# All value projections of sixteen heads made in the front block and kept in device memory

## The chip, the cores and the metric

The kernel runs on one core of one Trainium2 chip. A core has TensorE (matmuls and transposes), VectorE, ScalarE, GpSimd and SyncE (SP, which only issues transfers here), each with its own queue of instructions, worked off in order; semaphores join them. The profile calls them PE (its weight loads PEld), DVE, ACT, POOL and SP. The metric is the device time of one launch in microseconds, lower is better.

## The reference

Two transformer blocks on x of [2, 1024, 256], float32. The change lies in the first one:

```python
xn  = layernorm(x)
q, k, v = (einsum('bpd,hde->bphe', xn, W) + b for each of W_Q, W_K, W_V)   # 16 heads of 128
q, k = rotary(q), rotary(k)
s   = einsum('bqhd,bkhd->bhqk', q, k) / sqrt(128);  s = where(causal, s, 0)
m   = max(|s|); sgn = sign(s)
w   = sgn * exp(sgn * s - m);  w = w / (sum(|w|) + 1e-6)
z   = einsum('bkhd,bhqk->bqhd', v, w);  attn = einsum('bqhd,hdm->bqm', z, W_O) + b_O
gate, up = xn @ lut[gate_idx].T, xn @ lut[up_idx].T        # 688 wide, a table of 16 numbers
ffn = (silu(gate) * up) @ lut[down_idx].T
x   = x + attn + ffn
```

The value projection is the line with W_V: for each head, 2048 tokens by 256 by 128. A second block (gated attention and a ternary feed-forward) follows; the change doesn't touch it.

## The kernel before

Three blocks of code run behind one another, with a barrier between them: `front_block`, `heads_block`, `back_block`. Nearly every product is made in three parts (`split_products`, L77 to L79): an operand is split into a rounded upper half (`_hi`) and a remainder (`_lo`), and hi x hi, hi x lo and lo x hi are added up in PSUM. ScalarE makes the upper halves, VectorE or GpSimd the lower ones.

**Front.** x is loaded in four groups of 512 tokens. VectorE makes the statistics of all four and normalises them, TensorE transposes them (L382) into `xt_hi` and `xt_lo`, features on partitions. The weights of the feed-forward are decoded from indices in 12 pieces: VectorE takes the four bits (L292), ScalarE makes six and GpSimd two of eight candidates (L207, L248), VectorE selects with seven predicated copies (L362), ScalarE and GpSimd make the halves (L231, L271). From piece 5 on, the hidden layer of the first token group is worked between the pieces (`hidden(0, m - FIRST)`); the other three groups follow after the decode. For a group, TensorE makes 6 gate and up products and then the down products (L400 to L402) into the PSUM tile `down`, which VectorE adds to `acc` (L337).

**Heads.** A unit is one head of one batch, 1024 tokens: 32 units. Each engine has a written order of operations for a slot, in which the unit u is at its scores, u + 1 at its projections and u - 1 at its product with the values and its output; the loop runs over slots. TensorE has four PSUM banks for all but the scores, handed out in the order of `JOBS`; `take_bank` waits until the job four places before has been read. For a unit, TensorE makes K0, Q0, K1, Q1 (the projections of keys and queries in two halves of tokens), which VectorE rotates (`rotate`, L850, L853), GpSimd sums (`rotation_sum`, L777), ScalarE and GpSimd split (`qk_upper` L670, `qk_lower` L787). The fourth rotation waits until GpSimd has split the second. Scores of 128 queries j = 0 to 7 against (j + 1) x 128 keys go to two PSUM tiles; then come sign (ScalarE L640), mask (GpSimd L762), magnitudes and maximum (VectorE L824), negate (VectorE L834), exp (ScalarE L649), the multiply (GpSimd L770), transposes (TensorE L974), their copy `weights_t` (VectorE L873), and the sum of magnitudes `total` (ScalarE L658).

For the values, TensorE projects V0 and V1 with features on partitions, ScalarE copies them with the bias to `vt` (L681), TensorE transposes them in two sets of four (`values_transpose`, L1003), and ScalarE copies them to `v` (L692), tokens on partitions. `value_product` (L991) then makes z from `v` and `wt`, ScalarE and VectorE split z (`z_upper` L703, `z_lower` L892), `output` (L1017 to L1019) makes the contribution to the result and `add_out` (L906) adds it.

SP loads the weights of a head ahead, `load_qkv` in odd and `load_o` in even slots. The order of TensorE's slot shows where the values stand:

```python
transposes(0, 1); score(0, 5); value_product(-1, 1, 1); score(0, 6); transposes(0, 2)
project(1, V0); transposes(0, 3); output(-1, 0); score(0, 7); output(-1, 1)
transposes(0, 4); values_transpose(1, 0); project(1, V1); score(1, 0); transposes(0, 5)
output(-1, 2); transposes(0, 6); score(1, 1); values_transpose(1, 1); output(-1, 3)
```

## Time and profile before

| | |
|---|---|
| time, median of 3 runs (lowest to highest) | 1374.12 us (1373.16 to 1374.39) |
| the profiled execution: its time, its span | 1373.98 us, 1371.7 us |
| TensorE busy | 1227.6 us, 89% |
| VectorE busy | 1060.7 us, 77% |
| GpSimd busy | 983.3 us, 72% |
| ScalarE busy | 842.1 us, 61% |
| mean granted clock of TensorE | 0.956 |
| read and written in device memory | 17.30 MB, 2.10 MB |

The span runs from the first to the last instruction of the profiled execution. Busy times are unions over the span; a share is a mean over stages that have different limits. The granted clock is a share of 2.4 GHz; the two levels are 1.2 and 2.4 GHz, so a value between them is a mean over time. An idle time is put down to the event that ended it.

### The profile page before, as it was taken

How to read it: one execution, taken by the hardware profiler on the slowest of the kernel's cores; microseconds unless marked ns; L12 is line 12 of the kernel's file. 1: busy time of each engine (PE TensorE's matmuls, PEld its weight loads, DVE VectorE, ACT ScalarE, POOL GpSimd, SP SyncE). 2: the span in 40 equal slices, each digit the busy share in tenths (PEclk: the TensorE clock that was granted, in tenths of full speed). 3: DMA queues.
4: the chain of work that ended last, by engine and by line, in shares of the span. 5: the costliest groups of instructions: out<-in, count | busy, mean ns of one | idle time of the engine just before them, and what ended most of it. 6: DMA issues, size and time to landing. Idle time of an engine off the chain costs nothing. (4 is left out here: it accounts for less than half of the span.)

```text
span 1371.7 us, 20965 instructions
## 1 busy us (share of the span) xinstructions
PE 1227.6 (89%) x6466; PEld 979.6 (71%) x6466; DVE 1060.7 (77%) x2384; ACT 842.1 (61%) x1692; POOL 983.3 (72%) x930
## 2 busy tenths in 40 slices
PE   1257987899999999999999999999999999856976
PEld 1136875687878777788777778787877778635876
DVE  5984215789888888888888888888888888658633
ACT  2663323777777676777777677777767677725421
POOL 2563325988888888888888888888888887616442
PEclk9977997999999999999999999999999999978788
DMA  5000000000000000000000000000000000020001
GB/s 179 0 1 1 0 1 12 17 1 17 1 17 1 17 16 1 17 1 16 1 16 15 3 17 1 16 1 16 1 16 16 2 5 1 1 96 1 1 16 46
DMA packets 11740, 20.74 MB, mean 15 GB/s; under 512 B 1392, under 2 KB 8048, under 8 KB 11632
## 3 DMA queue, kind: packets, MB, share of 16 engines
q1 hardware_dynamic: 11056, 17.14, 3.9%
q10 hardware_dynamic: 576, 2.26, 0.4%
q8 instruction: 55, 0.90, 0.3%
q14 instruction: 53, 0.43, 0.1%
HBM read 17.30 MB, written 2.10 MB: 14 GB/s over the span
## 5 line engine op out<-in xcount | busy, mean ns | idle before, releaser
L770 POOL TENSOR_TENSOR a_g<-a_g,a_e 128x128 f32<-128x128 f32 (+7 forms) x256 | 365.2, 1427 | 52.2 <-ACT a_e L649 50.3
L640 ACT ACTIVATE a_g<-a_scores 128x128 f32<-128x128 f32 (+7 forms) x256 | 166.0, 649 | 174.5 <-PE a_scores L79 123.6
L991 PE MATMUL a_bank<-a_wt,a_v 128*128 128x512 f32 (+3 forms) x768 | 266.4, 490 | 2.3 <-DVE a_wt L873 1.3
L649 ACT ACTIVATE a_e<-a_e,a_nmax 128x128 f32<-128x128 f32 (+7 forms) x256 | 197.2, 770 | 88.1 <-DVE a_nmax L834 88.1
L873 DVE COPY a_wt<-a_bank 128x512 f32<-128x512 f32 (+3 forms) x384 | 208.9, 551 | 21.8 <-PE a_bank L974 18.4
L991 PEld LDWEIGHTS a_bank<-a_wt,a_v 128*128 128x128 f32 x768 | 139.7, 191 | 101.2 <-issue 80.8
L824 DVE CUSTOM_DVE_ANT_0 a_e<-a_scores,a_g 128x128 f32<-128x128 f32 (+7 forms) x256 | 189.9, 751 | 11.1 <-POOL a_g L762 6.4
L853 DVE SCALAR_TENSOR_TENSOR a_rot_b<-a_bank,a_bias,a_sin 64x512 f32<-64x512 f32 x256 | 192.1, 750 | 3.7
L974 PE MATMUL a_bank<-ident,a_g 128*128 128x128 f32 x1152 | 184.9, 274 | 6.9 <-DVE a_z_lo L892 3.3
L777 POOL TENSOR_TENSOR a_rot_a<-a_rot_a,a_rot_b 128x512 f32<-128x512 f32 x128 | 164.8, 1287 | 24.5 <-DVE a_rot_b L853 24.5
L762 POOL TENSOR_TENSOR a_g<-a_g,a_tri 128x128 f32<-128x128 f32 x256 | 117.5, 459 | 84.9 <-ACT a_g L640 83.9
L77 PE MATMUL a_bank<-xt_hi,a_w_hi 128*128 128x512 f32 x384 | 167.8, 437 | 11.2 <-DVE a_rot_b L853 7.6
L658 ACT ACTIVATE a_e<-a_g 128x128 f32<-128x128 f32 (+7 forms) x256 | 172.7, 675 | 1.1 <-POOL a_g L770 1.1
L974 PEld LDWEIGHTS a_bank<-ident,a_g 128*128 128x128 f32 x1152 | 139.9, 140 | 36.8 <-issue 27.3
L787 POOL TENSOR_TENSOR a_qk_lo<-a_rot_a,a_qk_hi 128x512 fp32r<-128x512 f32 x128 | 164.9, 1289 | 0.7 <-ACT a_qk_hi L670 0.7
L79 PE MATMUL a_bank<-xt_hi,a_w_lo 128*128 128x512 f32 x384 | 154.4, 402 | 0.0
L78 PE MATMUL a_bank<-xt_lo,a_w_hi 128*128 128x512 f32 x384 | 153.8, 401 | 0.0
L850 DVE SCALAR_TENSOR_TENSOR a_rot_a<-a_bank,a_bias,a_cos 128x512 f32<-128x512 f32 x128 | 95.7, 747 | 59.1 <-POOL a_qk_lo L787 42.3
L77 PE MATMUL a_scores<-a_qk_hi 128*128 128x512 f32 (+3 forms) x384 | 138.6, 361 | 1.9 <-DVE a_top L824 1.4
L79 PE MATMUL a_scores<-a_qk_hi,a_qk_lo 128*128 128x512 f32 (+3 forms) x384 | 133.2, 347 | 0.0
L78 PE MATMUL a_scores<-a_qk_lo,a_qk_hi 128*128 128x512 f32 (+3 forms) x384 | 132.8, 346 | 0.0
L906 DVE SCALAR_TENSOR_TENSOR acc<-a_bank,a_rec,acc 128x256 f32<-128x256 f32 x256 | 111.8, 479 | 20.2 <-PE a_bank L1019 19.3
(194 smaller groups left out, 2493.7 us busy)
## 6 DMA issues: line engine op xcount, KB each, us to landing
a_raw<-in_w_qkv SPq DMA_DIRECT2D x16, 385.5 KB, 3.0
acc<-in_x SPq DMA_DIRECT2D x4, 512.0 KB, 12.1
a_raw_o<-in_w_o SPq DMA_DIRECT2D x16, 128.0 KB, 3.0
out<-acc SPq DMA_DIRECT2D x8, 256.0 KB, 2.2
f_idx<-in_idx ACTq DMA_DIRECT2D x2, 688.0 KB, 6.7
f_idx<-in_idx ACTq DMA_DIRECT2D x1, 768.0 KB, 9.8
b_w_in<-in_w_in SPq DMA_DIRECT2D x1, 768.0 KB, 4.4
b_w_raw<-in_w_fc SPq DMA_DIRECT2D x1, 640.0 KB, 7.1
```

What stands on the lines that cost most here:

```text
L77: pe.matmul(out, whi, xhi, start=(i == 0), stop=False, **flags)
L78: pe.matmul(out, whi, xlo, start=False, stop=False, **flags)
L79: last = pe.matmul(out, wlo, xhi, start=False, stop=(i == n - 1), **flags)
L640: act.activation(g[:, j % 4, 0:(j + 1) * P], scores[j % 2][:, 0:(j + 1) * P], ACT.Sign).then_inc(sign_done, 1)
L649: act.activation(r, r, ACT.Exp, bias=nmax[:, w.batch, t:t + 1], scale=1.0).then_inc(exp_done, 1)
L658: act.activation(e[:, t % 4, 0:(t + 1) * P], g[:, t % 4, 0:(t + 1) * P], ACT.Abs, accum_out=den[:, w.batch, t:t + 1]).then_inc(sum_done, 1)
L770: pool.tensor_tensor(a, a, e[:, t % 4, 0:(t + 1) * P], ALU.mult).then_inc(mult_done, 1)
L824: dve.tensor_tensor_reduce(e[:, j % 4, 0:(j + 1) * P], scores[j % 2][:, 0:(j + 1) * P], g[:, j % 4, 0:(j + 1) * P], SCALE, 0.0, ALU.mult, ...
L853: last = dve.scalar_tensor_tensor(out=rot_b[b:b + 64, m % 2, :], in0=ps[a:a + 64, :], scalar=bias[a:a + 64, mat:mat + 1], in1=sin[a:a + 64 ...
L873: dve.tensor_copy(wt[half][:, a:b, col:col + P], src).then_inc(wt_done, 1)
L974: last = pe.transpose(bank[:, (k - a) * P:(k - a + 1) * P], g[:, t % 4, k * P:(k + 1) * P], ident[:, :])
L991: last = pe.matmul(bank[:, a:CH], v[:, w.batch, k, :], wt[c][:, k, a:CH], start=(k == 0), stop=(k == 4 * c + 3))
```

## The change

The values of all heads are projected in the front block. For four heads at a time (q = 0 to 3) and 128 tokens at a time, TensorE makes [128 tokens, 512 = 4 heads x 128] from `xt` (stationary) and the value weights (moving), with the bias as a matmul of 64 rows, mostly zeros, against ones: 64 products `values(n)` into the four banks of `down`. ScalarE copies each to `v_out`, SP stores it in `v_scr` in device memory. The products run from before the decode and through it, five to a piece; the hidden layer of the first group now comes after the decode with the others. SP loads the value weights and, element by element, their bias ahead of each q. The order of statistics, normalisation and transposes is rearranged so that products can begin before all groups are ready. In the heads block the projections V0 and V1, their copies, their transposes and the weight halves for them are gone from all queues, and SP loads `v` of a unit from `v_scr`.

```diff
         def _(sp):
-            sp.dma_start(lut_sb[:, :], lut[0, :].partition_broadcast(P)).then_inc(lut_in, 16)
             x_v = x.rearrange("(g t p) d -> g p t d", p=P, t=TG)
-            for g in range(G):
+
+            def load_values(q):
+
+                wait(sp, wvlo_done, q)
+                for i in range(4):
+                    sp.dma_start(raw_v[:, :, i * DH:(i + 1) * DH],
+                                 w_qkv[4 * q + i, :, MV:MV + KT * DH].rearrange("p (k n) -> p k n", k=KT)
+                                 ).then_inc(rawv_in, 16)
+                wait(sp, vb_done, q)
+                sp.wait_ge(zeroed, 1)
+                for row in (0, 32):
+                    sp.dma_start(vb_raw[row:row + 1, :], w_qkv[4 * q:4 * q + 4, :, MV + KT * DH + 2]
+                                 .rearrange("h n -> (h n)").unsqueeze(0),
+                                 allow_slow_non_contiguous=True).then_inc(vbraw_in, 16)
+
+            sp.dma_start(acc[:, 0:TG, :], x_v[0]).then_inc(x_in[0], 16)
+            sp.dma_start(acc[:, TG:2 * TG, :], x_v[1]).then_inc(x_in[1], 16)
+            load_values(0)
+            for g in range(2, G):
                 sp.dma_start(acc[:, g * TG:(g + 1) * TG, :], x_v[g]).then_inc(x_in[g], 16)
+            sp.wait_ge(ones_done, 2)
             sp.dma_start(bo[:, :], b_o[0, :].partition_broadcast(P)).then_inc(bo_in, 16)
 
-            sp.wait_ge(xn_done, G)
+            def store_values(n):
+                q, t = n // T, n % T
+                sp.wait_ge(vout_done, n + 1)
+                sp.dma_start(v_scr[t, :, q * VW:(q + 1) * VW], v_out[:, n % 4, :]).then_inc(v_stored[n % 4], 16)
+
+            for n in range(NV):
+                if n % T == 0 and n // T + 1 < NG:
+                    load_values(n // T + 1)
+                store_values(n)
             load_first_head(sp)
+            for i in range(4):
+                sp.wait_ge(v_stored[i], 16 * NV // 4)
 
...
+            def value_weights(q):
+
+                act.wait_ge(rawv_in, 64 * (q + 1))
+                if q >= 2:
+                    act.wait_ge(val_done, T * (q - 1))
+                act.activation(wv_hi[:, q % 2, :, :], raw_v[:, :, :], ACT.Copy).then_inc(wvhi_done, 1)
+                act.wait_ge(vbraw_in, 32 * (q + 1))
+                act.activation(vb[0:64, q % 2, :], vb_raw[0:64, :], ACT.Copy).then_inc(vbhi_done, 1)
+
+            def values(n):
+
+                act.wait_ge(val_done, n + 1)
+                if n >= 4:
+                    act.wait_ge(v_stored[n % 4], 16 * (n // 4))
+                act.activation(v_out[:, n % 4, :], down[:, n % 4, :], ACT.Copy).then_inc(vout_done, 1)
+
+            def candidate_of(m, j):
...
+                act.activation(candidate(m, j, cols), bit[:, m % 2, 0, 0:cols], ACT.Identity,
...
+                if c == 0 and i == 0:
+                    for k in range(4):
+                        act.wait_ge(v_stored[k], 16 * NV // 4)
...
+            for g in range(3):
+                roots(g)
+            value_weights(0)
+            upper(0)
+            roots(3)
+            for g in range(1, G):
+                upper(g)
+            done = 0
             act.wait_ge(dlut_done, 1)
-            candidates(0)
             for m, (off, cols) in enumerate(PIECES):
-                if m < G:
...
+                for j in range(ACT_CANDS):
+                    candidate_of(m, j)
+                    if j:
+                        if done % T == 4 and done // T + 1 < NG:
+                            value_weights(done // T + 1)
+                        values(done)
+                        done += 1
+                if m:
+                    off, cols = PIECES[m - 1]
+                    act.wait_ge(sel_done, 7 * m)
+                    act.activation(w_hi[:, off:off + cols], candidate(m - 1, 0, cols),
+                                   ACT.Copy).then_inc(whi_done, 1)
...
+            for n in range(done, NV):
+                values(n)
+            for c in range(G):
                 for i in range(IT):
                     hidden(c, i)
 
...
+            def value_weights(q):
+                pool.wait_ge(wvhi_done, q + 1)
+                pool.tensor_tensor(wv_lo[:, q % 2, :, :], raw_v[:, :, :], wv_hi[:, q % 2, :, :].bitcast(F32),
+                                   ALU.subtract).then_inc(wvlo_done, 1)
...
             for m, (off, cols) in enumerate(PIECES):
+                candidates(m)
                 if m < G:
...
-            for c in range(1, G):
+                if m in (1, 4, 7):
+                    value_weights(m // 3 + 1)
+                if m:
...
+
+                dve.wait_ge(vbhi_done, q + 1)
+                dve.tensor_tensor(vb[32:33, q % 2, :], vb_raw[32:33, :], vb[32:33, q % 2, :].bitcast(F32),
+                                  ALU.subtract).then_inc(vb_done, 1)
...
+            statistics(0)
+            for g in range(G):
+                if g == 2:
+                    value_bias(0)
+                normalise(g)
+                if g + 1 < G:
+                    statistics(g + 1)
+                if g:
+                    lower(g - 1)
...
+                if m in (2, 5, 8):
+                    value_bias(m // 3 + 1)
...
-                if 0 <= m - FIRST < IT:
-                    hidden(0, m - FIRST)
-            add_down(0)
-            for c in range(1, G):
+            for c in range(G):
                 for i in range(IT):
                     hidden(c, i)
                 add_down(c)
...
+            def values(n):
+
+                q, t = n // T, n % T
+                if t == 0:
+                    pe.wait_ge(wvlo_done, q + 1)
+                    pe.wait_ge(vb_done, q + 1)
+                if n >= 4:
+                    pe.wait_ge(vout_done, n - 3)
+                r = slice(t * P, (t + 1) * P)
+                o = down[:, n % 4, :]
+                pe.matmul(o, ones_v[0:64, :], vb[0:64, q % 2, :], start=True, stop=False)
+                for kt in range(KT):
+                    pe.matmul(o, xt_hi[:, kt, r], wv_hi[:, q % 2, kt, :], start=False, stop=False)
+                    pe.matmul(o, xt_hi[:, kt, r], wv_lo[:, q % 2, kt, :], start=False, stop=False)
+                    last = pe.matmul(o, xt_lo[:, kt, r], wv_hi[:, q % 2, kt, :], start=False, stop=(kt == KT - 1))
+                last.then_inc(val_done, 1)
...
+            transposes(0)
+            transposes(1)
+            pe.wait_ge(ones_done, 2)
+            for g in range(G):
+                if g == 1:
+                    transposes(2)
+                    transposes(3)
+                pe.wait_ge(xt_lo_done, KT * (g + 1))
+                for t in range(g * TG, (g + 1) * TG):
+                    values(t)
+            for n in range(T, NV):
+                values(n)
...
-            ("pv", -1, 1), ("tr", 0, 1), ("tr", 0, 2), ("proj", 1, V0), ("tr", 0, 3),
-            ("out", -1, 0), ("out", -1, 1), ("tr", 0, 4), ("vtr", 1, 0), ("proj", 1, V1),
-            ("tr", 0, 5), ("out", -1, 2), ("tr", 0, 6), ("vtr", 1, 1), ("out", -1, 3),
+            ("pv", -1, 1), ("tr", 0, 1), ("tr", 0, 2), ("tr", 0, 3),
+            ("out", -1, 0), ("out", -1, 1), ("tr", 0, 4),
+            ("tr", 0, 5), ("out", -1, 2), ("tr", 0, 6), ("out", -1, 3),
             ("tr", 0, 7)]
...
+            def load_values(w):
+
+                if (w + -2).exists():
+                    sp.wait_ge(pv_done, (w + -2).count(2, 2))
+                sp.dma_start(v[:, w.batch, :, :], v_scr[w.batch * QT:(w.batch + 1) * QT, :,
+                             w.head() * DH:(w.head() + 1) * DH].rearrange("t p n -> p t n")
+                             ).then_inc(v_in[w.batch], 16)
...
                     load_qkv(u.head(2))
+                if u.exists():
+                    load_values(u)
...
-                z_upper(-1, 1); sign(0, 6); exp(0, 5); total(0, 3); weights_qk_hi(1); values_t(1, 0)
-                sign(0, 7); exp(0, 6); values(1, 0); qk_upper(1, 2); values_t(1, 1); total(0, 4)
-                sign(1, 0); weights_v_hi(1); values(1, 1); exp(0, 7); total(0, 5); qk_upper(1, 3)
+                z_upper(-1, 1); sign(0, 6); exp(0, 5); total(0, 3); weights_qk_hi(1)
+                sign(0, 7); exp(0, 6); qk_upper(1, 2); total(0, 4)
+                sign(1, 0); next_bias(1); exp(0, 7); total(0, 5); qk_upper(1, 3)
...
-                mask(0, 1); weights_o_lo(-2); rotation_sum(1, 0); mask(0, 2); weights_v_lo(0)
+                mask(0, 1); weights_o_lo(-2); rotation_sum(1, 0); mask(0, 2)
...
-                    pe.wait_ge(v_done, w.count(2, part + 1))
+                    if part == 0:
+                        pe.wait_ge(v_in[w.batch], 16 * (w.head() + 1))
...
-                project(1, V0); transposes(0, 3); output(-1, 0); score(0, 7); output(-1, 1)
-                transposes(0, 4); values_transpose(1, 0); project(1, V1); score(1, 0); transposes(0, 5)
-                output(-1, 2); transposes(0, 6); score(1, 1); values_transpose(1, 1); output(-1, 3)
+                transposes(0, 3); output(-1, 0); score(0, 7); output(-1, 1)
+                transposes(0, 4); score(1, 0); transposes(0, 5)
+                output(-1, 2); transposes(0, 6); score(1, 1); output(-1, 3)
                 transposes(0, 7)
```

## Rows read from the trace of the kernel before

**Rows 1.** Stretches: start:end, length, busy us by engine, clock, DMA share, GB/s.
```profile
8.00:10.00 2.00, 0.00 (x0) 0.00 (x0) 0.00 (x0) 0.00 (x0) 0.00 (x0) 1.00 1.03 418
...
97.00:126.00 29.00, 19.87 (x92) 17.84 (x91) 19.13 (x33) 11.65 (x21) 14.84 (x11) 0.65 0.00 1
...
282.00:600.00 318.00, 317.56 (x1718) 252.18 (x1717) 281.03 (x645) 229.38 (x460) 272.05 (x266) 1.00 0.03 9
...
1160.00:1191.00 31.00, 28.94 (x162) 22.47 (x161) 20.74 (x58) 23.41 (x47) 21.79 (x23) 1.00 0.00 1
```

**Rows 2.** TensorE in order of time, one unit: start, us, line, what.
```profile
600.48 0.40 PE L77 MATMUL a_bank<-xt_hi,a_w_hi 128*128 128x512 f32 x1
...
601.88 0.39 PE L77 MATMUL a_scores<-a_qk_hi 128*128 128x512 f32 x1
...
611.31 0.48 PE L77 MATMUL a_bank<-xt_hi,a_w_hi 128*128 128x512 f32 x1
...
612.79 0.60 PE L974 MATMUL a_bank<-ident,a_g 128*128 128x128 f32 x4
...
616.47 0.60 PE L1003 MATMUL a_bank<-ident,a_vt 128*128 128x128 f32 x4
...
618.32 0.22 PE L77 MATMUL a_scores<-a_qk_hi 128*128 128x128 f32 x1
```

**Rows 3.** Waits of 252 to 1160 us: who, for whom, us, times, longest.
```profile
DVE a_rot_a L850 <- POOL a_qk_lo L787: 36.6, 31, 1.2
...
DVE acc L906 <- PE a_bank L1019: 18.1, 44, 0.4
...
DVE a_wt L873 <- PE a_bank L974: 15.6, 30, 0.7
...
DVE a_z_lo L892 <- ACT a_z_hi L703: 12.4, 30, 0.8
...
DVE a_rot_a L850 <- PE a_bank L79: 5.9, 29, 0.2
```

**Rows 4.** VectorE in order of time, one unit.
```profile
618.16 1.22 DVE L824 CUSTOM_DVE_ANT_0 a_e<-a_scores,a_g 128x1024 f32<-128x1024 f32 x1
...
626.91 0.69 DVE L892 TENSOR_TENSOR a_z_lo<-a_bank,a_z_hi 128x512 fp32r<-128x512 f32 x1 [0.52 <-ACT a_z_hi L703]
...
638.44 0.75 DVE L850 SCALAR_TENSOR_TENSOR a_rot_a<-a_bank,a_bias,a_cos 128x512 f32<-128x512 f32 x1 [1.19 <-POOL a_qk_lo L787]
...
648.32 1.22 DVE L824 CUSTOM_DVE_ANT_0 a_e<-a_scores,a_g 128x1024 f32<-128x1024 f32 x1
```

**Rows 5.** ScalarE and GpSimd in order of time, same unit.
```profile
621.37 1.14 ACT L649 ACTIVATE a_e<-a_e,a_nmax 128x1024 f32<-128x1024 f32 x1
...
622.59 2.38 POOL L770 TENSOR_TENSOR a_g<-a_g,a_e 128x1024 f32<-128x1024 f32 x1 [0.50 <-ACT a_e L649]
...
625.26 1.05 ACT L658 ACTIVATE a_e<-a_g 128x1024 f32<-128x1024 f32 x1
...
626.30 0.58 ACT L703 ACTIVATE a_z_hi<-a_bank 128x512 fp32r<-128x512 f32 x1
```

**Rows 6.** DMA loads and stores: count, size, median us to landing.
```profile
out<-acc SPq DMA_DIRECT2D x8, 256.0 KB, 2.2
...
b_b_q<-in_b_q SPq DMA_DIRECT2D x1, 1.0 KB, 4.4
```

**Rows 7.** The front block in order of time.
```profile
10.24 1.41 DVE L303 BATCH_NORM_STATS2 f_stats<-acc 128x6 f32<-128x256 f32 x4 [6.34 <-DMA acc<-in_x]
...
61.38 2.92 ACT L207 ACTIVATE f_cand<-f_bit,f_lut,f_dlut 128x344 f32<-128x344 int32 x5
...
176.07 0.40 PE L77 MATMUL f_gate<-xt_hi,f_w_hi 128*114 128x512 f32 x1
```

**Rows 8.** The tile f_down: ns min/median/max, first and last start.
```profile
L337 DVE TENSOR_TENSOR acc<-acc,f_down x4: 1220/1222/1222, 125.4 to 201.7; 128x1024 f32<-128x1024 f32 x4
```

**Rows 9.** The tile a_v, the copies of the values.
```profile
L692 ACT ACTIVATE a_v<-a_bank x64: 584/595/601, 220.6 to 1169.9; 128x512 f32<-128x512 f32 x64
```

More of the change, by code:

```diff
@@ L80, in split_products, with front_block @@
     return last
[L83 removed]
+def front_block(nc, x, idx, lut, b_o, w_qkv, v_scr, ident_d, acc, xt_hi, xt_lo, ident, load_first_head):
     G = 4
@@ L183, in _, with roots @@
                 act.dma_start(idx_sb[:, a:b], idx[:, a:b]).then_inc(idx_in[i], 16)
-            for g in range(G):
+            def roots(g):
                 act.wait_ge(var_done, g + 1)
@@ L311, in _, with normalise @@
                                   ALU.add).then_inc(var_done, 1)
-            for g in range(G):
+            def normalise(g):
                 dve.wait_ge(std_done, g + 1)
@@ L364, in _ @@
                         n += 1
-                if 0 <= m - FIRST < IT:
-                    hidden(0, m - FIRST)
-            add_down(0)
-            for c in range(1, G):
+            for c in range(G):
                 for i in range(IT):
@@ L385, in _, with transposes @@
-            pe.wait_ge(xt_lo_done, G * KT)
+            def transposes(g):
+                pe.wait_ge(xn_done, g + 1)
+                for n in range(KT * g, KT * (g + 1)):
+                    kt = n % KT
+                    if n >= 4:
+                        pe.wait_ge(xt_lo_done, n - 3)
+                    for t in range(TG):
+                        last = pe.transpose(xtb[n % 4][:, t * P:(t + 1) * P],
+                                            xn[:, g * TG + t, kt * P:(kt + 1) * P], ident[:, :])
+                    last.then_inc(xt_tr, 1)
```

248 lines of the change are left out of this document (112 added, 136 removed).

## The prediction

> **What bounds the kernel now.** I read the table of stretches first. The program is three blocks behind one another: the front block (to 203 us), the heads (203 to 1217) and the back block, which the change doesn't touch. Within the front, TensorE is busy 19.9 us of the last 29 us of the decode; in the heads it is busy 317.6 of 318 us, VectorE 281.0, GpSimd 272.1, ScalarE 229.4 [rows 1]. So TensorE bounds the heads, and in the front it has room while the weights are decoded. The second view is TensorE's queue in one unit, in order of time; it says what the values cost there [rows 2].
>
> The third is the list of waits of the heads. It matters because VectorE is 88% busy, so what becomes the bound when TensorE is relieved is decided by what VectorE waits for. In 252 to 1160 us, 30 units, it waits 36.6 us for GpSimd's lower half of the rotated queries, and 18.1 + 15.6 + 12.4 + 5.9 = 52.0 us for results that come from TensorE (12.4 of it by way of ScalarE's z_hi) [rows 3]. The fourth is VectorE's own order of time around one unit: from one 1024-wide magnitude to the next is 648.32 - 618.16 = 30.16 us [rows 4]. The mean over the heads is (1169.9 - 220.6)/31 = 30.6, less 0.1 because the last copy of the values is the second of its pair [rows 9]: 30.5 us per unit.
>
> **Part 1: the heads, what is removed.** In each unit TensorE loses the two value projections and eight transposes. V0 occupies its queue from 611.31 to 612.79, 1.48 us; one set of four transposes and V1 together from 616.47 to 618.32, 1.85 us; the second set is again 0.36 [rows 2]. That is 3.69 us of about 30.5, or 3.69 x 32 = 118 us if all of it came out. ScalarE loses four copies of 512 columns (0.6 us each) and half a weight copy, GpSimd a 256-column subtraction of every second unit; neither engine is the bound.
>
> **What of it comes out.** It doesn't come out whole, because VectorE's queue is nearly as long. Its busy time is 281.0/318 x 30.5 = 27.0 us per unit [rows 1] and no instruction of it is removed. To it comes the wait for GpSimd, 36.6/30 = 1.2 us per unit: the fourth rotation needs the lower half of the second one, which GpSimd makes only after the sum of the third rotation, so this loop has no TensorE in it and stays. That already makes 28.2.
>
> Next I walk VectorE's queue in three stretches of the shown unit, leaving out its waits for TensorE [rows 4]:
> - From magnitude 7 (618.16) to z_lower (626.91), 8.75 us. Here stand the waits of add_out 2 and 3, of the first rotation and of z_lower. They don't add up to a gain, since z_lower hangs on another chain: negate 7, exp 7 on ScalarE (621.37), the 1024-wide multiply on GpSimd (622.59), total 7 (625.26), z_hi (626.30) [rows 5]. Only what stands ahead of negate 7 shortens it: the wait of add_out 2. There are 44 waits of add_out, 0.41 us each, in 30 units [rows 3], so it occurs in 14 of them and is worth 14 x 0.41 = 5.8 us; and 0.1 us in half of the units where the copy of the values stood before exp 7, 1.5 us. The other waits move into a longer wait of z_lower.
> - From z_lower to the fourth rotation (638.44), 11.53 us: VectorE is in use throughout except for GpSimd's 1.2. Nothing comes out.
> - From there to the next magnitude 7 (648.32), 9.88 us: the wait for the transposes behind V0 vanishes, 15.6 us in 30 units [rows 3]. Small gaps of 0.1 us in this stretch go with it, about 5 us in all with those of the first stretch.
>
> Sum 5.8 + 1.5 + 15.6 + 5 = 28 us over 30 units, 0.93 per unit; with the first slot and the one more unit I take **30 us** for the heads. Bounds: 20 (only the transposes' wait and the add_out) and 52 (all four waits vanish).
>
> I checked that GpSimd and the score chain don't stop this walk: score 1 follows magnitude 7 and is short, and GpSimd's multiply 7 can start about when exp 7 ends, with only 0.1 to 0.2 us to spare, so a further gain isn't there. TensorE then has 26.8 us of work in a unit of about 29.5, with gaps that I walk to 1 to 1.3 us at most; from 1160 to 1191 us it idles 2.1 us of 31 and the granted clock stays at 1.00 [rows 1], so I count on full clock.
>
> **Part 2: the loads per unit.** Each unit gets a 512 KB load, on SP's queue, behind the loads of weights. It waits for the value product of the unit two back and is needed a whole slot later, some 15 us; a transfer of half its size, 256 KB, lands in 2.2 us [rows 6]. Hidden, cost 0; without that cover it would cost its landing time, 2.2 to 4.4 us per unit. What waits behind it on SP, the next head's weights, has a slot of room as well. TensorE's wait is once per product and has nothing in front.
>
> **Part 3: the front, what is added.** TensorE makes 64 products of 7 matmuls with 512 columns. In the heads, 6 such matmuls take 601.88 - 600.48 = 1.40 us, so 7 take 1.63 and 64 products take 104 us [rows 2]. ScalarE needs a 512-column copy for each, 0.58 us as z_hi [rows 5], beside candidates of 2.92/5 = 0.58 us [rows 7]: one of each is 1.2 us, under TensorE's 1.63. So during the decode, 5 values to a piece, TensorE sets the pace: 8.2 us per piece, where ScalarE has 11 x 0.58 and one weight copy, some 6.9, and VectorE about 19.1/3 = 6.4 (three pieces in the last 29 us [rows 1]).
>
> When do they begin? The first x has landed at 10.24 us [rows 7]. Statistics (2.0), normalise (1.6), statistics, normalise and statistics again in the new order put the third variance at about 20; then the value weights' upper half, the copy of the bias, xt_hi and xt_lo: first product at about 24.3. Four products run to about 32.5 (the first ones at the low clock, below), then TensorE transposes the last two groups, and product 4 waits until ScalarE has copied product 0, which stands behind these groups and two candidates: about 37.8. From there 60 products are 97.8 us; a gap of 3 to 4 us before them may put the engine at 1.2 GHz again for some microseconds, where a product takes twice as long; I put 1.5 for it. The last product ends at **137 us** (135 to 144).
>
> **What is moved.** The hidden layer of the first token group ran inside the decode and now comes after it. Before, its products filled gaps, at a granted clock of 0.65 of full in the last 29 us [rows 1]. Now four whole groups come after the last product. A group takes (201.7 - 125.4)/3 = 25.4 us [rows 8]. The last one needs 26.8 from its first gate product (176.07 [rows 7]) to the end of the block (201.7 + 1.2 = 202.9), and the first silu waits until the last stores have landed, while TensorE has 5.6 us of gate and up products ready: about 0.9. So the block ends at 137 + 0.9 + 3 x 25.4 + 26.8 = 240.9 instead of 202.9: **38 us later** (36 to 47). The additions to GpSimd (four subtractions of 1024 columns, 2.4 us each as its multiply of that width [rows 5]) and VectorE (four of one row) lie in the room which these engines have in 8.2 us.
>
> **Stores.** 64 x 256 KB are 16.8 MB in 104 us, 161 GB/s. The same engines moved 418 GB/s from 8 to 10 us [rows 1], and a 256 KB store lands in 2.2 us [rows 6], against four buffers, 4 x 1.63 = 6.5 us. Hidden, and the rival below is about the loads between them.
>
> **Sum.** 1373.98 (the profiled execution; its span of 1371.7 and 2.3 around it, 0.1 under the median of 1374.12) + 38 - 30 = **1382 us**.
>
> **The bias loads.** Four times, two loads fetch 512 single elements each from rows that lie apart. Nothing in the trace has this form. The nearest row is a load of 1 KB in 128 pieces of 8 bytes, 4.4 us to landing [rows 6]. Low bound 2.2 us, as the store; high bound four times the row, 17.6. ScalarE waits for them in the middle of its queue, with copies that free TensorE's banks behind. It has 6.5 us from the issue to its own wait and three banks (4.9 us) more. I take 5 us, nearer to the row: hidden. At 17.6 each block of 16 products would lose about 9 us, some 37 in all.
>
> By the Trainium skill (DMA: Bandwidth & Descriptors, Rules for kernel authors) a strided last dimension is lowered to one descriptor per element and should be rearranged. That speaks against this load, and no run so far shows it. By that rule the loads have 512 descriptors, and it is the rival B below with its time; without it the sum stays.
>
> **Rivals.**
> - A, faster: VectorE is let go by all four waits, because negate 7's chain overlaps better than I walked it. For it: they are 52 us, and the shown waits of z_lower are only 0.4 us each. Against: from exp 7 to z_hi the chain of [rows 5] is 1.14 + 2.38 + 1.05 of work in 4.93 us, and ScalarE has its other queued operations between them. It gives 1374 + 38 - 52 = 1360; it decides from 38 us of gain, that is 1.25 us per unit. Chance 0.20. Its extreme, all of TensorE's 3.69 us for 31 units, gives 1374 + 38 - 114 = 1298; VectorE's 28.2 us would have to shrink. 0.05.
> - B, slower: the bias loads stall the products, 1382 + 37 = 1419 at the high bound; half of it is likelier. 0.12.
> - C, no change: the heads give back just what the front loses, 1374. 0.08.
> - My forecast, 1377 to 1404: 0.55.
>
> **How the numbers follow.** Above 1404 lies half of B, 0.07, and below 1342 the extreme of A and a part of A, 0.08; the range 1342 to 1406 leaves out little more than 0.15. The forecast's own range is 1372 to 1396 (front 36 to 47, heads 20 to 38). 0.2% is 2.7 us, about what a measurement can tell from no change. Faster is A, 0.25; same C, 0.08; slower the rest, 0.67.
>
> **What would show it.** After the change: the front block ends near 241 us, with TensorE full from 38 us on at full clock; 1024-wide magnitudes come every 29.5 us; VectorE's wait for GpSimd stays at 1.2 us per unit, its waits for transposes are gone, and that of z_lower has grown to about 0.9; TensorE is 90% busy in the heads. I am wrong if the step in the heads is under 29.0, if products in the front don't follow every 1.63 us, or if VectorE waits for product results that I took as early.

## The result and the profile after

| | before | after |
|---|---|---|
| median, us | 1373.64 | 1404.17 |
| runs, us | 1372.24 to 1374.39 (4) | 1402.44 to 1407.79 (4) |
| span of the profiled execution, us | 1371.7 | 1401.2 |

The ratio is 1.0227 (95% interval 1.0203 to 1.0251): the change costs 30.5 us. The two spans differ by 29.5 us, and a walk along them says where. Each place is an event that both traces have:

| from ... to | before | after | difference |
|---|---|---|---|
| start to the end of the front block (last f_down addition) | 202.89 | 269.17 | +66.28 |
| to the first 1024-column magnitude | 48.95 | 47.00 | -1.95 |
| to the last of them, 31 units on | 941.93 | 904.05 | -37.88 |
| to the end | 177.89 | 180.93 | +3.04 |

The forecast was 1382 us, 8 us more than before: +38 in the first row and -30 in the second and third. Measured are +66.3 and -39.8, so the front went wrong by 28 us, and the heads by 10 in the other direction (by 8 in the medians of the kernel with the heads alone, below). The last row is the end of the last unit and the back block, which the change doesn't touch: the kernels run below have between 176.2 and 181.5 us there, with no order in it by the parts of the change that they have. I count its 3 us for nothing, here and below.

**The front.** The windows of the changed kernel, with the columns of [rows 1]:

```profile
core 0: us, PE busy (x) PEld busy (x) DVE busy (x) ACT busy (x) POOL busy (x), PEclk, DMA share, GB/s
43.00:165.00 122.00, 122.00 (x421) 74.65 (x421) 79.95 (x131) 83.57 (x150) 50.62 (x41) 0.99 0.45 145
200.00:269.00 69.00, 67.91 (x397) 57.72 (x396) 14.56 (x19) 18.81 (x31) 20.95 (x17) 1.00 0.00 1
316.00:1220.00 904.00, 848.97 (x4429) 652.18 (x4430) 800.30 (x1906) 610.40 (x1220) 786.44 (x770) 1.00 0.10 27
```

From 43 to 165 us TensorE is busy for the whole 122 us, at a mean granted clock of 0.99; VectorE and ScalarE have about a third of it to spare, GpSimd and the DMA engines more than half. So the products are paced by TensorE, as forecast, but 60 of them take 122 us, 2.03 each, and not 1.63. One product in TensorE's timeline (start, duration, what):

```profile
59.74 0.50 PE L515 MATMUL f_down<-f_vb,f_ones_v 64*128 64x512 f32 x1
60.17 0.50 PE L517 MATMUL f_down<-f_wv_hi,xt_hi 128*128 128x512 f32 x1
60.51 0.39 PE L518 MATMUL f_down<-f_wv_lo,xt_hi 128*128 128x512 f32 x1
60.75 0.40 PE L519 MATMUL f_down<-f_wv_hi,xt_lo 128*128 128x512 f32 x1
60.98 0.39 PE L517 MATMUL f_down<-f_wv_hi,xt_hi 128*128 128x512 f32 x1
61.21 0.39 PE L518 MATMUL f_down<-f_wv_lo,xt_hi 128*128 128x512 f32 x1
61.45 0.39 PE L519 MATMUL f_down<-f_wv_hi,xt_lo 128*128 128x512 f32 x1
61.76 0.50 PE L515 MATMUL f_down<-f_vb,f_ones_v 64*128 64x512 f32 x1
```

Read the starts, since the durations overlap. Between 128-row matmuls they are 0.23 to 0.24 us apart. They are 0.31 apart into the 64-row bias matmul, 0.43 out of it, and 0.34 for the one after: 1.08 us where three ordinary steps take 0.70. That is 0.38 to 0.39 us per product, and nothing in the busy shares marks it: TensorE counts as busy throughout.

It is not any change of row count. In the same trace the 512-column matmuls of 128 rows go over into down products of 114 rows and 256 columns:

```profile
182.62 0.39 PE L78 MATMUL f_up<-xt_lo,f_w_hi 128*115 128x512 f32 x1
182.85 0.39 PE L79 MATMUL f_up<-xt_hi,f_w_lo 128*115 128x512 f32 x1
183.09 0.28 PE L551 MATMUL f_down<-f_w_hi,f_ht_hi 114*128 114x256 f32 x1
183.21 0.28 PE L552 MATMUL f_down<-f_w_lo,f_ht_hi 114*128 114x256 f32 x1
```

The step into them is 0.24 us like the ones before, the next 0.12 for half the columns. On the way back (191.59, 191.71, 191.95 us) it is 0.12 and 0.24 again.

The other part of the delay is at the start. SyncE's queue, then VectorE and ScalarE:

```profile
5.94 6.15 SPq L205 DMA_DIRECT2D f_vb_raw<-in_w_qkv  x2
12.14 5.43 SPq L213 DMA_DIRECT2D acc<-in_x  x2
```

```profile
20.83 1.41 DVE L387 BATCH_NORM_STATS2 f_stats<-acc 128x6 f32<-128x256 f32 x4 [5.54 <-DMA acc<-in_x]
22.89 0.20 ACT L239 ACTIVATE f_std<-f_veps 128x4 f32<-128x4 f32 x1 [9.22 <-DVE f_veps L394]
25.08 1.29 DVE L411 TENSOR_TENSOR xt_lo<-f_gate,xt_hi 128x512 fp32r<-128x512 f32 x2 [2.22 <-ACT xt_hi L246]
26.40 0.68 DVE L418 TENSOR_TENSOR f_vb<-f_vb_raw,f_vb 1x512 fp32r<-1x512 f32 x1
```

The two element-wise bias loads hold SyncE for 6.15 us, the third piece of x is issued behind them, and VectorE waits 5.54 us for it. ScalarE's third root waits for these statistics, and in ScalarE's order the upper half of the value weights, the bias and xt_hi stand behind that root; VectorE's xt_lo and bias subtraction follow. So TensorE's first product starts at 27.2 us instead of the 24.3 forecast. The fifth is at 42.1, not 37.8: the other 1.4 us lie in the first four products, which pay the 0.39 us too.

After the products the forecast holds again: the hidden layer of the first group starts at 164.7, and the four additions of the down product (last column: first and last start) are 25.3 us apart, as in [rows 8]:

```profile
L450 DVE TENSOR_TENSOR acc<-acc,f_down x4: 1221/1222/1222, 191.9 to 267.9; 128x1024 f32<-128x1024 f32 x4
```

**The heads.** The 1024-column magnitudes of successive units are alternately 29.37 and 29.09 us apart, mean 29.23; before they are 30.17 and 30.84 apart, mean 30.50 ([rows 4] have one of the shorter). These are the steps of the steady run; the last of the 31 is shorter in both (27.41 and 27.13), which is why the table has 37.9 us and not 31 x 1.27. Waits of the changed kernel from 316 to 1220 us (total, times, longest):

```profile
DVE a_rot_a L971 <- POOL a_qk_lo L909: 53.7, 60, 1.2
PE a_scores L77 <- DVE a_top L945: 29.2, 32, 2.5
DVE a_z_lo L1013 <- ACT a_z_hi L830: 24.7, 31, 3.5
PE a_bank L1127 <- DVE a_z_lo L1013: 16.3, 30, 0.6
DVE a_wt L994 <- PE a_bank L1094: 0.2, 1, 0.2
```

VectorE's waits for TensorE in [rows 3] are all but gone (18.1, 15.6 and 5.9 us to under 1), and TensorE now waits for VectorE. What came back is VectorE's wait for GpSimd, 36.6 to 53.7 us: once per unit before, twice now.

One row of the group table that no step of the forecast names changed more than any other of VectorE's. The first is from the kernel before, the second from the changed one:

```profile
L881 DVE TENSOR_SCALAR a_den_eps<-a_den 128x4 f32<-128x4 f32 x62 | 28.5, 460 | 0.0
```

```profile
L1002 DVE TENSOR_SCALAR a_den_eps<-a_den 128x4 f32<-128x4 f32 x62 | 11.5, 185 | 0.0
```

The operation adds 1e-6 to four numbers per partition. It lost 17 us of busy time without being touched. The kernel before, one of them on VectorE and what GpSimd was doing:

```profile
630.70 0.75 DVE L881 TENSOR_SCALAR a_den_eps<-a_den 128x4 f32<-128x4 f32 x1
```

```profile
630.14 1.29 POOL L787 TENSOR_TENSOR a_qk_lo<-a_rot_a,a_qk_hi 128x512 fp32r<-128x512 f32 x1
```

GpSimd's subtraction ends at 631.43, VectorE's addition at 631.45. Of the 64 such additions in the kernel before, the 46 that take more than 0.2 us all end within 0.03 us of the end of GpSimd's instruction, and the other 18 found none running. A wait is hidden inside the duration. In the changed kernel only 17 take more than 0.2 us; most of the others start in the last 0.2 us of a GpSimd instruction or between two. This agrees with the Trainium skill, "SBUF — State Buffer", Who interferes with whom: VectorE and GpSimd share a pair of SBUF ports under an exclusive lock, and a VectorE tensor_scalar may need it. Not every small one waits: the one of a single column (L834) takes 0.14 to 0.16 us in all its 256 instances, at 630.63 too, in the middle of the GpSimd instruction shown.

### The profile page after: what moved, and what is told of

The parts are those of the page before. It is cut to its first block and busy times, and to the rows that moved or that the text cites. A ratio compares the mean times of both kernels' runs of the same rounds, so it can differ in the third digit from the quotient of the medians.

```text
span 1401.2 us, 20474 instructions
## 1 busy us (share of the span) xinstructions
PE 1250.0 (89%) x6274; PEld 953.7 (68%) x6274; DVE 1047.9 (75%) x2388; ACT 812.0 (58%) x1620; POOL 973.6 (69%) x921
## 2 busy tenths in 40 slices
DMA packets 62810, 56.38 MB, mean 40 GB/s; under 512 B 7408, under 2 KB 50928, under 8 KB 62704
## 3 DMA queue, kind: packets, MB, share of 16 engines
q1 hardware_dynamic: 61984, 52.81, 12.7%
## 5 line engine op out<-in xcount | busy, mean ns | idle before, releaser
L892 POOL TENSOR_TENSOR a_g<-a_g,a_e 128x128 f32<-128x128 f32 (+7 forms) x256 | 364.2, 1423 | 36.6 <-ACT a_e L799 36.6
L994 DVE COPY a_wt<-a_bank 128x512 f32<-128x512 f32 (+3 forms) x384 | 205.9, 550 | 2.3 <-PE a_bank L1094 0.2
L945 DVE CUSTOM_DVE_ANT_0 a_e<-a_scores,a_g 128x128 f32<-128x128 f32 (+7 forms) x256 | 190.3, 752 | 14.7 <-POOL a_g L884 6.5
L1094 PE MATMUL a_bank<-ident,a_g 128*128 128x128 f32 x1152 | 180.2, 274 | 8.5 <-DVE a_z_lo L1013 3.6
L77 PE MATMUL a_bank<-xt_hi,a_w_hi 128*128 128x512 f32 x256 | 113.0, 441 | 19.2 <-DVE a_rot_b L974 15.6
L77 PEld LDWEIGHTS a_scores<-a_qk_hi 128*128 128x128 f32 x384 | 72.8, 190 | 51.9 <-issue 38.4
L79 PE MATMUL a_bank<-xt_hi,a_w_lo 128*128 128x512 f32 x256 | 103.2, 403 | 0.0
```

Of the source, the lines that this page charges most:

```text
L77: pe.matmul(out, whi, xhi, start=(i == 0), stop=False, **flags)
L79: last = pe.matmul(out, wlo, xhi, start=False, stop=(i == n - 1), **flags)
L892: pool.tensor_tensor(a, a, e[:, t % 4, 0:(t + 1) * P], ALU.mult).then_inc(mult_done, 1)
L945: dve.tensor_tensor_reduce(e[:, j % 4, 0:(j + 1) * P], scores[j % 2][:, 0:(j + 1) * P], g[:, j % 4, 0:(j + 1) * P], SCALE, 0.0, ALU.mult, ...
L994: dve.tensor_copy(wt[half][:, a:b, col:col + P], src).then_inc(wt_done, 1)
L1094: last = pe.transpose(bank[:, (k - a) * P:(k - a + 1) * P], g[:, t % 4, k * P:(k + 1) * P], ident[:, :])
```

## The experiments

Times are medians where a kernel was run more than once; bias_twice, no_bias, bias_paired, front_alone, no_den_eps and before_no_den_eps were run once, so for them the trace counts for more than the total. The kernel before took 1372.68, 1372.09, 1372.97 and 1373.5 us beside the four sets of runs.

### The front

**The bias matmul with 128 rows.**

```
-pool.memset(vb_raw[0:64, :], 0.0)                        # and bo, ones_v likewise
+pool.memset(vb_raw[:, :], 0.0)
-pe.matmul(o, ones_v[0:64, :], vb[0:64, q % 2, :], start=True, stop=False)
+pe.matmul(o, ones_v[:, :], vb[:, q % 2, :], start=True, stop=False)
```

> The bias matmul of each product is given 128 rows (the 64 more are zeros) instead of 64. In the changed kernel a product takes 2.02 us instead of the 1.63 us of seven 512-column matmuls, and the step into and out of the 64-row matmul is where the starts are 0.43, 0.34 and 0.31 us apart instead of 0.23. Theory: the change between a 64-row and a 128-row stationary side costs 0.39 us per product, so the period falls to 1.63 us, the last product ends near 141 us instead of 164.7, and the whole loses 64 x 0.39 = 25 us: about 1379. Rival 1: something else paces the products (ScalarE's copy and candidate, a store, a bank): the period stays at 2.02 and the time at 1404. Rival 2: the first matmul of an accumulation into a fresh bank costs the 0.39 us whatever its rows: also 1404.

Measured 1375.33 us, ratio to before 1.0024 (1.0014 to 1.0034): 29 us less than the changed kernel for twice the rows. The period of a product is 1.61 us:

```profile
60.27 0.39 PE L515 MATMUL f_down<-f_vb,f_ones_v 128*128 128x512 f32 x1
60.49 0.40 PE L517 MATMUL f_down<-f_wv_hi,xt_hi 128*128 128x512 f32 x1
60.73 0.40 PE L518 MATMUL f_down<-f_wv_lo,xt_hi 128*128 128x512 f32 x1
...
61.88 0.40 PE L515 MATMUL f_down<-f_vb,f_ones_v 128*128 128x512 f32 x1
```

The first magnitude comes 24.7 us earlier (291.44 for 316.17), and 64 x 0.39 is 25.0. The 64 rows were the cost; both rivals fall.

**The bias matmul twice.** A second copy of the line, with start=False.

> The 64-row bias matmul is issued twice in a row (so the value bias counts double in the output). Theory of the switch: only 0.23 us more per product, period 2.25 us, total +15 us, near 1419. Rival: every 64-row matmul costs 0.62 us by itself: period 2.64, +40 us, near 1444.

Measured 1421.12 us. In the stream the products follow every 2.25 us, for 2.02 with one bias matmul:

```profile
60.86 0.49 PE L515 MATMUL f_down<-f_vb,f_ones_v 64*128 64x512 f32 x1
61.20 0.39 PE L516 MATMUL f_down<-f_vb,f_ones_v 64*128 64x512 f32 x1
61.52 0.50 PE L518 MATMUL f_down<-f_wv_hi,xt_hi 128*128 128x512 f32 x1
...
63.11 0.49 PE L515 MATMUL f_down<-f_vb,f_ones_v 64*128 64x512 f32 x1
```

So the second 64-row matmul costs 0.23 us, as an ordinary one does, and the rival's 0.62 falls. The last product starts 19.4 us later (182.2 for 162.8) instead of 64 x 0.23 = 14.7, because some of the first products ran at the lower clock: from 46 to 54 us the granted clock is 0.54 here and 1.00 in the changed kernel.

**No bias matmul.** The line is left out, and the first matmul of each product has start=True.

> The bias matmul is left out of the products (the value bias is missing from the output). Theory of the switch: six 512-column matmuls at 0.2325, period 1.40 us, 64 x 0.62 = 40 us less, near 1364; ScalarE (about 1.2 us per product with its candidate) should not pace it. Rival 2 (the first matmul of an accumulation costs 0.39 us more): period 1.79, 15 us less, near 1389. Rival 1 (another engine paces): 2.02 as before.

Measured 1370.37 us, only 5.0 us less than with 128 rows, where the six-matmul product should have given 15. In the stream the products follow every 1.37 us, so the start of an accumulation is no cost either. The theory's number is missed because TensorE now has to wait. It is busy 76.7 of 82 us, where it had no gap before, and the products end at 130.6:

```profile
43.00:125.00 82.00, 76.69 (x325) 62.19 (x325) 73.88 (x122) 73.14 (x137) 49.58 (x37) 0.97 0.57 187
```

```profile
61.70 0.76 PE L516 MATMUL f_down<-f_wv_hi,xt_hi 128*128 128x512 f32 x1 [4.12 <-issue]
129.98 1.01 POOL L375 TENSOR_TENSOR f_w_lo<-f_chosen,f_w_hi 128x384 fp32r<-128x384 f32 x1 [2.29 <-ACT f_w_hi L320]
```

The first row is the product that opens the second set of value weights, after a gap of 4.12 us: by the program it waits for VectorE's bias subtraction of that set, which stands among the decode and ends at 61.6 us. The products behind it run at the lower clock for a while (0.66 from 61.7 to 66 us). A second gap, of 1.2 us at 97.5, is a wait for a bank that ScalarE empties late, having waited itself for the weights of the fourth set. The other row is the last piece of the decoded feed-forward weights, at 130.0 us; in the kernel before the same piece starts at 118.8. ScalarE has decode and products in one order (after each candidate but the first it copies a product), so each holds the other.

**The bias matmuls of two products together.**

```
+if n % 2 == 0:
+    for k in (n, n + 1):
+        pe.matmul(down[:, k % 4, :], ones_v[0:64, :], vb[0:64, q % 2, :], start=True, stop=False)
```

> The changed kernel with the 64-row bias matmuls of two products issued one after the other, ahead of both products, so that TensorE passes between 64-row and 128-row work half as often. Theory of the switch: 32 x 0.39 = 12 us less, the last product ends near 153 us, total near 1392. Rival (each 64-row matmul carries the cost): no change, 1404.

Measured 1391.49 us, 12.7 less than the changed kernel with the same matmuls in another order. Each pair is left and entered once:

```profile
62.38 0.39 PE L522 MATMUL f_down<-f_wv_hi,xt_lo 128*128 128x512 f32 x1
62.70 0.73 PE L515 MATMUL f_down<-f_vb,f_ones_v 64*128 64x512 f32 x2
63.36 0.50 PE L520 MATMUL f_down<-f_wv_hi,xt_hi 128*128 128x512 f32 x1
63.70 0.39 PE L521 MATMUL f_down<-f_wv_lo,xt_hi 128*128 128x512 f32 x1
```

The cost sits in the passage between 64-row and 128-row work, not in the 64-row matmul. This fits the Trainium skill, "TensorEngine Tiling (Array Packing)", Key Properties, where a change of the tiling mode drains the engine. That the 64-row matmul counts as another mode here, and the ones of 114 and 115 rows don't, is my reading; the runs show the price, 0.39 us for one passage there and back, and not the mechanism. The forecast did not use the rule.

**x ahead of the bias.** The loads of the third and fourth piece of x are issued before load_values(0).

> The last two loads of x are issued ahead of the loads of the value weights and bias on SyncE's queue. The element-wise bias loads held SyncE for 6.15 us ahead of them. Theory: statistics, the first products and the transposes come about 4 us earlier (fifth product at 38 instead of 42.1 us), total -4 us, near 1400. Rival: the value weights then land later and hold the first product, so that nothing is gained or up to 3 us is lost (1404 to 1407).

Measured 1398.38 us (ratio 1.0193, 1.0178 to 1.0208), 5.8 less than the changed kernel, but the trace gives the order only 1.6 of them: the fifth product starts at 40.5 instead of 42.1 us, and 3 of the span's 5.0 us are in the back block. The third statistics start at 15.25 instead of 20.83 us, and then the value weights are late in their place, as the rival had it:

```profile
4.75 8.53 SPq L199 DMA_DIRECT2D f_raw_v<-in_w_qkv  x4
13.32 3.11 SPq L205 DMA_DIRECT2D f_vb_raw<-in_w_qkv  x2
21.32 1.06 ACT L254 ACTIVATE f_wv_hi<-f_raw_v 128x1024 fp32r<-128x1024 f32 x1 [3.80 <-DMA f_raw_v<-in_w_qkv]
```

The four weight loads, which have no short elements, now hold SyncE for 8.53 us instead of 4.13, and the bias loads for 3.11 instead of 6.15. So the time that an issue holds the queue depends on what was issued ahead of it; how much of the 6.15 us is due to the form of the bias loads is not shown.

**Both together.**

> The changed kernel with only the two front repairs: 128-row bias and x loaded first. The 128-row bias took 28 us off alone and the x order 1.5 us of the front (5.8 us in the medians). If they add up: 1369 to 1374, that is level with the kernel before or up to 0.3% faster. Rival: with the 128-row bias the decode paces the front, and the earlier start of the products gives nothing: 1375.

Measured 1376.19 us (1.0020, 1.0009 to 1.0032), no better than the 128 rows alone, though its first magnitude is 4.2 us earlier (287.26 for 291.44). The profiled execution took 1373.19 us, near the lowest of eleven (1372.96 to 1381.35), so its trace doesn't speak for the median, and I leave the worth of the order open between 0 and 5 us. In that trace the front ends at 241.2 us, where the forecast had 240.9.

### The two halves of the change

**The heads alone, and the front alone.** For the first, front_block of the kernel before and `x.rearrange("(t p) d -> t p d", p=P)` as the source of v. For the second, heads_block of the kernel before.

> The front block of the kernel before with the heads block of the changed one: no value products are made, and each unit's load of v (512 KB, same rows of 512 bytes) takes its numbers from the first 128 columns of x, so the attention output is not that of the reference. In the two profiles the stretch from the front's end to the last 1024-column magnitude is 990.9 us before and 951.1 us after. Theory: the two parts add up, and this kernel takes 40 us less than before, about 1334. Rival: the 30 us of the forecast, about 1344. Rival: part of the 40 us comes from elsewhere in the changed kernel, and the gain is well under 30.

> The changed front block (products made and stored) with the heads block of the kernel before, which projects its values itself and never loads the stored ones. Theory: the parts add up, the front ends at 269 us instead of 203, and the whole takes 66 us more than before, about 1440. Rival: the 38 us of the forecast, about 1412.

Measured 1334.39 us (0.9732, 0.9716 to 0.9748) and 1438.87 us: 37.7 us less and 66.8 more than before. They add up to +29.1, and the whole change is +30.5, so within the noise the halves don't act on each other, and the rivals of 30 us for the heads and 38 us for the front both fall.

### What sets the step of a unit

**No addition of 1e-6**, in the changed kernel and in the one before: `dve.reciprocal(rec, den)` in place of the pair.

> The changed kernel without the 4-element addition of 1e-6 ahead of the reciprocal (that term is left out of the denominators). Its mean was 460 ns before and is 185 ns now, twice per unit. Theory 1: VectorE's chain sets the step of a unit, and 2 x 0.185 us x 31 units = 11 us go: 1393. Theory 2: GpSimd's chain sets the step (VectorE waits 1.7 us per unit for it), the time only turns into more of that wait, and the total stays within 3 us of 1404.

> The kernel before without the 4-element addition of 1e-6 (left out of the denominators). Its 460 ns each were mostly a wait for the GpSimd instruction under way, 28.5 us over the heads. Theory: TensorE sets the step, so within 3 us of the kernel before. Rival: VectorE's chain matters there too, and 6 to 28 us go.

Measured 1397.44 us and 1368.50 us: 6.7 and 4.5 us less. In the changed kernel that is half of theory 1's 11 us; the longer of the two alternating steps falls from 29.37 to 29.09 and the shorter stays. In the kernel before the mean step fell from 30.50 to 30.33, so even there, under a TensorE that was busy 99.5% of the time between the first and the last of these magnitudes, VectorE's hidden wait counted for a little, and only a little of its 28.5 us.

**Four rotation buffers**, in the changed kernel with both repairs of the front, and in the kernel before.

```
-rot_a = sb("a_rot_a", [P, 2, CH])          # rot_b too; m in place of m % 2 where they are used
+rot_a = sb("a_rot_a", [P, 4, CH])
-if m >= 2 or (w + -1).exists():
-    dve.wait_ge(qklo_done, w.count(4, m - 1))
+if (w + -1).exists():
+    dve.wait_ge(qklo_done, (w + -1).count(4, m + 1))
```

> The changed kernel with the 128-row bias, x loaded first, and four buffers for the rotated projections instead of two, so that VectorE's rotation no longer waits for GpSimd's subtraction of two rotations before (53.7 us in the heads). Without the buffers I expect 1404 - 28 - 4 = 1372. Theory 1 (VectorE sets the step, the wait is pure loss): up to 50 us less, 1322. Theory 2 (GpSimd's own chain of 25.3 us of work and its waits for ScalarE sets it): the wait moves to another place in VectorE's order, and 0 to 10 us go: 1362 to 1372.

> The kernel before with four rotation buffers and nothing else. There TensorE was busy 99.6% of the heads and VectorE's wait of 36.6 us for GpSimd was off the chain that sets the step. Theory: no change, within 3 us of the kernel before, so that the gain of the buffers exists only after the value projections are gone. Rival: the buffers are worth the same 7 us there: 1365.

The first took 1363.83 us (0.9946, 0.9926 to 0.9967), 12.4 less than with the two repairs alone. Its trace has 7.1 of them: the wait of 53.7 us is gone from the list, 3.0 us go ahead of the first magnitude and 4.2 in the 31 units, whose steps are now 29.21 and 28.78. (The first and the last step are 1.2 us longer each than with the repairs alone, or it would be 6.5.) The rest of the wait turned up elsewhere. These three rows, from 290 to 1190 us, were 53.3, 24.7 and 3.7 us in the changed kernel from 316 to 1220:

```profile
ACT a_g L790 <- PE a_bank L1094: 81.2, 62, 1.8
DVE a_z_lo L1013 <- ACT a_z_hi L830: 33.7, 31, 3.5
DVE a_e L945 <- issue: 28.7, 66, 1.5
```

The second took 1368.52 us (0.9970, 0.9958 to 0.9981). Its stretch between first and last magnitude is 941.89 us, before 941.93: as forecast, the buffers do nothing for the step there; the 5 us are ahead of the first magnitude (246.84 for 251.84), which I had not expected. So part of what the buffers give is no merit of the change.

**One of VectorE's copies on ScalarE**, on top of the four buffers, at two places of ScalarE's order.

```
 # copy_on_scalar                          # copy_earlier
 sign(0, 4)                                weights_t(-1); sign(0, 4)
 weights_t(-1); exp(0, 2)                  exp(0, 2)
```

> The run with four rotation buffers and both front repairs (1363.8), and in the heads one of VectorE's twelve copies of transposed weights per unit, the last (128x512, 0.68 us), made by ScalarE, which has 31% of the heads free after the change. Theory 1: VectorE's order is the longest chain in a unit, the step falls by 0.3 to 0.6 us, 10 to 19 us in all: 1345 to 1354. Theory 2: the step is set by the ring from score to sign to mask to magnitude, in which ScalarE now comes later by 0.6 us: no gain or up to 15 us lost, 1364 to 1379.

> As the run with the copy on ScalarE, but ScalarE makes the copy one step earlier in its order, ahead of the sign of the fifth score tile, where it stood idle for 1.5 us per unit in the run with four rotation buffers; TensorE then should no longer wait for it (48.4 us there). Theory 1 (VectorE's order is the longest chain of a unit after the change): 0.3 to 0.6 us less per unit than with four buffers alone, 1345 to 1354. Theory 2 (the ring of score, sign, mask and magnitude sets the step, whoever copies): 1361 to 1367. Theory 3 (any work put into ScalarE's order delays a sign that the ring waits for): over 1370.

At the first place: 1417.80 us (1.0352, 1.0319 to 1.0385), 54 us more than without, and here is why: behind the fifth sign, whose score TensorE makes only after two projections and another score, the copy comes so late that TensorE stands still for it.

```profile
DVE a_e L958 <- issue: 100.7, 66, 2.8
PE a_bank L1127 <- ACT a_wt L844: 48.4, 31, 1.6
```

One step earlier: 1364.04 us (0.9931, 0.9918 to 0.9944), level with 1363.83. That wait is gone, VectorE has 17.8 us less to do from 290 to 1190 us (788.84 for 806.63), and the steps are 29.21 and 28.77 as they were:

```profile
290.00:1190.00 900.00, 847.20 (x4443) 650.67 (x4442) 788.84 (x1878) 623.18 (x1249) 782.88 (x766) 1.00 0.09 26
```

```profile
DVE a_e L959 <- issue: 46.3, 65, 1.1
```

The 17.8 us came back whole as VectorE's idle time ahead of the magnitudes (28.7 us with the four buffers alone). Theory 2 is the one that survives: neither the amount of VectorE's work nor its wait for GpSimd sets the step. Yet VectorE's work isn't without effect: the 1e-6 addition, 11.5 us in the heads of the changed kernel, gave back 6.2 us there when it went. Why it counts and the copies don't is not settled. What remains is the ring from score (TensorE) through sign (ScalarE), mask (GpSimd) and magnitude (VectorE) back to the score after next. That it sets the step is argued and not shown: no run here shortened the ring itself, and the copy also put 0.5 us of work per unit into ScalarE's part of it, which could have hidden a gain.

## Why the forecast was wrong, step by step

- **Products in the front: wrong, and the cause of the miss.** The step that failed is the one in Part 3 that takes 7 matmuls from 6 of the heads: 1.40 us for 6, so 1.63 for 7. Seven of 128 rows do take 1.60 to 1.62, as bias_128rows and bias128_x_first show; the 64-row one among them adds 0.39 us, so that a product takes 2.02. That is 64 x 0.39 = 25 of the 27.7 us by which the products ended late (164.7 for 137). The working counted columns and never asked whether a matmul of 64 rows costs more among ones of 128. The kernel before has only four 64-row matmuls, of one column each in the back block, so its trace held no price for one in a dense stream; the working should have said so and bounded it.
- **Start of the products: wrong by 2.9 us** (24.3 forecast for the first, 27.2 measured; by the fifth it is 4.3, with 1.4 of the item above). The prediction called the bias loads hidden because their landing was, at 5 us. For the later sets that holds: the eight loads land in 5.8 us at the median (4.3 at the least; the first two take 11.4 and 13.0), the later ones are issued in 1.2 us a pair, and TensorE has no gap from 43 to 165 us, so that rival B did not come. The count of short pieces is as the rival's rule has it (7408 packets under 512 bytes for 1392 before, room for 8 x 512); the price is not. What the prediction left out is SyncE's queue at the start, where the issue of the first pair takes 6.15 us and delays two loads of x. Issuing x first gave back 1.6 us, since the value weights then came late.
- **With both repairs Part 3 holds.** In the trace of bias128_x_first the last product ends at 136.8 us (137 forecast) and the front at 241.2 (240.9).
- **Hidden layer of the first group after the decode: right.** 104.5 us from the last product to the end of the front, forecast 103.9.
- **Stores and loads through memory: right.** Hidden: 145 GB/s from 43 to 165 us without a gap on TensorE, and front_alone and heads_alone add up to within 1.4 us.
- **Heads: right in direction and in the main waits, 8 to 10 us short.** The waits on TensorE went, and TensorE fell to 94% busy (forecast 90). VectorE's wait for z rose from 0.5 to 0.8 us per unit (0.9 forecast). That the wait for GpSimd would stay at 1.2 us is wrong: 1.8. The fourth rotation's is 1.2 as before; the first rotation of a unit now waits too, 0.4 to 0.8 us. Against it stand the 17 us of the hidden wait in a_den_eps, which no step counted; on VectorE's books 13 us of the gain are less idle time and 24 less busy time. How much of the extra 8 to 10 us each is worth is not settled: without the addition, the step before falls by 0.17 us, 5 us over the 31 units.
- **VectorE's queue as what limits the gain: not borne out.** Taking 17.8 us of copies from it changed nothing. That the step of 29.23 came near the 29.5 forecast is partly luck: the wait for GpSimd is 0.6 us per unit longer than forecast, and the hidden wait 17/31 = 0.55 shorter.
- **The rivals and the range.** Heads gaining 52 us did not come, nor did no change. The total of 1404.17 lies inside 1342 to 1406 by luck, since 28 us too little for the front were set against 8 to 10 too little for the gain of the heads, and for a reason that none of its cases named. A slip besides: the bounds 36 to 47 and 20 to 38 give 1372 to 1401, not to 1396.

With 128 rows in the bias matmul the change still costs 0.2% (3 us): the heads' gain almost pays for the front. With x first and four rotation buffers besides, it is 0.5% faster than the kernel before (0.3 to 0.7%), level with copy_earlier and ahead of every other version here that computes the whole function. But the kernel before with the same buffers is 0.3% faster too (1368.52 us), so that of these 8 us only 3 to 5 belong to the change.

## What to carry to other kernels

Count a stream of matmuls by columns only after looking at its row counts: here 114 and 115 rows beside 128 cost nothing, and 64 rows cost 0.39 us per passage. The 64-row matmul among 128-row ones was cheaper padded with zeros. Price a load twice: by its landing, and by the time that its issue holds the queue ahead of the loads behind it. And before moving work off the busiest engine, take some away and see whether the step moves.

## What the runs showed of the hardware

- A 64-row 512-column matmul between 128-row ones: 0.39 us per passage there and back, on top of 0.23 us for the matmul itself; a second 64-row one behind it takes 0.23 more. Its weight load is hardly shorter (183 ns for 64 rows, 187 to 189 for 128). TensorE's busy share stays at 100% through it. Between 128 rows and 114 or 115 the steps show no such cost.
- A VectorE addition on 4 elements per partition, between SBUF tiles, takes 0.16 us alone and up to 0.75 while GpSimd works, ending within 0.03 us of GpSimd's instruction. One on a single element per partition takes 0.14 to 0.16 us throughout.
- Two loads of 512 single elements held SyncE for 6.15 us when issued behind 1.5 MB of other loads, 3.11 us behind x and the weights, and 1.2 us behind the weights alone. Four plain loads of 128 KB held it for 4.13 us behind 1 MB of x, 8.53 behind 2 MB, and 1.9 us later on.
